# Second attention of a two-layer ViT tower: keys projected first and masked in one operation per head and chunk, queries copied by chunk, value products placed around the scores

## The chip, the cores and the metric

The kernel runs on all 8 cores of one Trainium2 chip, two images on each core, with the same weights everywhere. Nothing is exchanged between cores. The metric is the device time of one execution in microseconds (us), that of the slowest core.

## What is computed

An image becomes 36 patch tokens; two class tokens stand before them, so each image has S = 38 tokens of width 256. Then come two layers. The second layer's attention, which the change is in, is this (16 heads of 16, causal mask):

```
h = h + L0_attn(layernorm(h))                      # differential attention over heads
h = h + L0_ffn(layernorm(h))
h = h + L1_attn(layernorm(h), q_proj, k_proj, v_proj, o_proj)
h = h + L1_ffn(layernorm(h))                       # 4 experts, top 1, then a layer norm

L1_attn:  q = X q_proj^T, k = X k_proj^T, v = X v_proj^T          # per head
          attn = softmax(where(causal, q k^T / sqrt(16), -inf))
          out  = (attn v) o_proj^T
```

## The kernel before

Everything of one core (two images, T = 76 tokens) lives on the chip from start to end; only weights arrive by DMA. Features lie on the 128 partitions in EC = 2 chunks of 128, tokens along the free axis. There is no scheduler: each engine's program is written out by hand in its order, and engines wait for each other on named counters (`wait("km_ready", 2)` waits until two increments have come). What stands first in an engine's program runs first, so a wait holds up all that is behind it on that engine.

The second attention goes like this. The first layer's FFN ends in hc2T, written by VectorE (L886). TensorE projects queries (`wq1`) and keys (`wk1`) with `turned_product` (L308), two output halves (js) of two accumulating products each. The layer norm's scale is found beside that: ScalarE squares hc2T (sq2), TensorE averages (var2, L329), ScalarE takes the root (std2, L715), VectorE the reciprocal (rstd2, L894), and TensorE spreads it over the partitions (L324, r2b). It is put into the keys alone. Keys are held as km[feature, chunk, head of the half, token], which is the key multiplied by a mask that keeps the 16 features of one head, so that one product over 64 partitions yields four heads' scores. VectorE makes them in two stages: `rmask` = r2b times hmask (L902, 304 columns), then km = key times rmask for each chunk (L907, 304 columns each).

`scores(c)` (L471) multiplies a chunk's queries by its km into banks that already hold the causal mask. `values(b)` (L462) computes one image's value rows from hc2T_rep, a threefold copy of hc2T that ScalarE makes (L711). L485 brings the scale of the value rows (vscale) onto the partitions of the keys; ScalarE copies it (L721) and applies it to the first image's value rows (v1, L726). The softmax over keys: VectorE's maxima (L915) and subtractions (L918), ScalarE's exponentials (L730), then TensorE turns the probabilities (L504), multiplies them with the values (L518), VectorE divides (L943, L944), TensorE turns the result (L526), ScalarE copies it by chunk (aT1, L736), and the output product with `wo1` follows (L308, into hc3T). `add_mean` (L317) adds row means of this and other products to bank 7, which is read only at the kernel's end. `keep_warm` (L299) issues products whose result nobody reads. wo1 is centred by its row means (nm_o1) on VectorE (L891, L895, L897).

Of the kernel before, what the change touches and what calls it, by code (L numbers as in the profile page):

```python
# [72 lines left out]
def tower_kernel(nc, embed, rows_sel, const, wqkv, w0, wl1, wr, b1, w1, wo2, gamma, out):  # L73
    with ExitStack() as ctx:
# [16 lines left out]
        for name, width in CONSTS.items():  # L91
# [84 lines left out]
        rmask = sb("rmask", [P, HR, T])  # L176
# [56 lines left out]
            hc2_ready xn1_ready sq2_clear sq2_ready var2_done rstd2_ready r2b_done rmask_ready vscale_done vscale_ready  # L233
# [3 lines left out]
            mean_done xbo_ready y_done h3b_ready h3_turned h3_rows_ready y_ready key0_done query0_done key1_done query1_done eps_set std1_ready std2_ready std4_ready mean4_ready""".split()  # L237
# [12 lines left out]
        y_out = [psum[0:T, 5 + c, 0:P] for c in range(EC)]  # L250
        up_bank = bank[1], bank[2], bank[4]
# [34 lines left out]
        def _(pe):  # L286
# [147 lines left out]
            spread(bank[3][:, 0:TP], rstd1[0:T, :], ident[0:T, 0:TP]).then_inc(ev["r1b_done"], 1)  # L434
# [21 lines left out]
            spread(bank[6][:, 32:32 + T], rstd2[0:TH, :], both).then_inc(ev["r2b_done"], 1)  # L456
            turned_product(halves(bank[3]), wk1, hc2T, js=(1,)).then_inc(ev["k1_done"], 1)
            def values(b):
# [18 lines left out]
            wait("q1_copied")  # L477
# [11 lines left out]
            wait("rmask_ready")  # L489
# [32 lines left out]
            keep_warm(3)  # L522
# [4 lines left out]
            keep_warm(2)  # L527
            wait("wo1_ready")
            for j in range(EC):
# [233 lines left out]
        def _(dve):  # L763
# [15 lines left out]
            def step(ins):  # L779

                need(mark(ins))
# [408 lines left out]
```

## Time and profile before

| what | value |
|---|---|
| median of 3 runs | 63.41 us (63.22 to 63.46) |
| the profiled execution's own time | 64.23 us |
| its span, first to last instruction, slowest core (core 7) | 62.4 us (cores: 61.3 to 62.4) |
| TensorE busy, weight loads busy | 54.6 us (88%), 46.6 us (75%) |
| VectorE, ScalarE, GpSimd busy | 27.1 us, 22.7 us, 12.7 us |
| chain that ended last, by engine | TensorE 63%, VectorE 13%, DMA 13%, ScalarE 2%, issue 2% |

The rows are those of core 7, with times from the first instruction on. PE is TensorE's matmul side and PEld its weight loads, DVE VectorE, ACT ScalarE, POOL GpSimd. An fp32 matmul instruction of the kernel is two records in the trace, so `L462 x4` is one call of `values`. Records of an engine overlap a little where instructions follow each other without a wait.

### The profile page before, as it was taken

The numbers are of one execution on the slowest core, as the hardware profiler recorded it, in microseconds if no ns is written. First come the engines' busy times: TensorE is split into PE (matmuls) and PEld (weight loads), VectorE is DVE, ScalarE is ACT, GpSimd is POOL, SyncE is SP. The second block draws the span as 40 slices with busy tenths as digits, with TensorE's granted clock in tenths as the row PEclk, the third lists the DMA queues.
The fourth block names the chain that finished last, engine by engine and source line by source line (L and its number), as shares of the span: only waits on it lengthen the run. The fifth ranks groups of instructions, "written<-read, shape, count | busy, mean of one in ns | idle before, by whom it ended". The sixth has DMA issues, their size and how long they took to land.

```text
span 62.4 us, 1222 instructions; the slowest of 8 cores (61.3 to 62.4 us)
## 1 busy us (share of the span) xinstructions
PE 54.6 (88%) x466; PEld 46.6 (75%) x466; DVE 27.1 (43%) x96; ACT 22.7 (36%) x64; POOL 12.7 (20%) x37
## 2 busy tenths in 40 slices
PE   4999575989999979999999999999999999999400
PEld 3766223677988757869959769999999999999300
DVE  1000000767969923327779872579710611000560
ACT  2500000055939647337847513822430110131900
POOL 6920001747903982000002200300000000000000
PEclk9999999999999999999999999999999999999995
DMA  0897999999979999999963000000000000000001
GB/s 0 194 257 129 200 272 316 329 335 315 277 248 352 299 341 373 289 352 331 320 241 118 21 0 0 0 0 0 0 10 0 0 0 0 0 0 0 0 0 53
DMA packets 2549, 9.32 MB, mean 149 GB/s; under 512 B 452, under 2 KB 880, under 8 KB 1776
## 3 DMA queue, kind: packets, MB, share of 16 engines
q1 hardware_dynamic: 2480, 9.19, 47.8%
q10 hardware_dynamic: 64, 0.06, 0.4%
q8 instruction: 3, 0.05, 0.3%
q14 instruction: 2, 0.02, 0.1%
HBM read 9.17 MB, written 0.08 MB: 148 GB/s over the span
## 4 chain that ended last, share of the span: by engine, by line
PE 63%; DVE 13%; DMA 13%; ACT 2%; issue 2%; SPq 1%; DVEq 0%; ACTq 0%
PE psum L608 19%; DMA embed_sb<-in_embed 13%; PE psum L308 8%; PE psum L575 5%; PE psum L299 4%; PE psum L549 3%; PE psum L462 3%; PE psum L317 2%; PE psum L404 2%; DVE prod L833 2%; DVE psum L835 2%; PE psum L324 2%; PE psum L339 2%; PE psum L359 2%; SPq L266 1%
## 5 line engine op out<-in xcount | busy, mean ns | idle before, releaser
L608 PE MATMUL psum<-wide,w_sb 128*128 128x128 f32 (+1 forms) x112 | 14.6, 270 | 0.0
L608 PEld LDWEIGHTS psum<-wide,w_sb 128*128 128x128 f32 x112 | 14.0, 192 | 0.0
L299 PE MATMUL psum<-still 128*128 128x256 bf16 x50 | 8.9, 332 | 0.9 <-POOL still L1040 0.9
L299 PEld LDWEIGHTS psum<-still 128*128 128x128 bf16 x50 | 5.8, 121 | 2.5 <-POOL still L1040 0.9
L575 PE MATMUL psum<-wo_sb,wide 128*76 128x128 f32 x32 | 5.9, 274 | 0.0
L339 PE MATMUL psum<-embed_sb 128*76 128x256 f32 x12 | 3.6, 428 | 1.8 <-DMA embed_sb<-in_embed 1.8
L800 DVE BATCH_NORM_STATS2 stats<-psum 76x6 f32<-76x256 f32 x1 | 0.4, 428 | 10.1 <-PE psum L339 10.1
L339 PEld LDWEIGHTS psum<-embed_sb 128*76 128x76 f32 x12 | 1.9, 172 | 3.4 <-DMA embed_sb<-in_embed 2.7
L665 ACT ACTIVATE hc0T<-psum 128x76 f32<-128x76 f32 x2 | 0.4, 234 | 10.2 <-PE psum L350 10.2
L754 ACT ACTIVATE wide<-up_b 128x76 f32<-128x76 f32 x6 | 1.5, 264 | 7.0 <-DVE up_b L983 7.0
L983 DVE TENSOR_TENSOR up_b<-psum,b_tok 128x76 f32<-128x76 f32 x5 | 1.2, 237 | 6.4 <-PE psum L608 6.1
L308 PE MATMUL psum<-wide,wl_sb 128*128 128x128 f32 x24 | 3.6, 284 | 0.0
L575 PEld LDWEIGHTS psum<-wo_sb,wide 128*76 128x76 f32 x32 | 3.5, 148 | 0.0
L359 PE MATMUL psum<-wqkv_sb,hc0T 128*76 128x128 f32 (+1 forms) x20 | 3.0, 296 | 0.2 <-ACT hc0T L665 0.2
L308 PEld LDWEIGHTS psum<-wide,wl_sb 128*128 128x128 f32 x24 | 3.1, 191 | 0.1
L1007 DVE BATCH_NORM_STATS2 stats<-psum 76x6 f32<-76x128 f32 x2 | 0.5, 295 | 5.3 <-PE psum L575 5.3
L1099 POOL TENSOR_TENSOR vb<-v,const_sb 114x240 f32<-114x240 f32 x1 | 0.6, 615 | 10.2 <-ACT v L726 10.2
L308 PE MATMUL psum<-wide,w_sb 128*128 128x128 f32 x16 | 2.6, 295 | 0.0
L359 PEld LDWEIGHTS psum<-wqkv_sb,hc0T 128*76 128x76 f32 x20 | 2.2, 147 | 0.5 <-issue 0.3
L376 PEld LDWEIGHTS psum<-prod,const_sb 76*76 76x76 f32 x32 | 2.3, 148 | 0.4 <-DVE prod L827 0.4
L376 PE MATMUL psum<-prod,const_sb 76*76 76x64 f32 x32 | 2.4, 234 | 0.2 <-DVE prod L827 0.2
L1038 POOL TENSOR_TENSOR rstd<-var,expo 76x2 f32<-76x2 f32 (+1 forms) x2 | 1.3, 660 | 5.8 <-DVE var L957 5.3
(198 smaller groups left out, 101.3 us busy)
## 6 DMA issues: line engine op xcount, KB each, us to landing
w_sb<-in_w SPq DMA_DIRECT2D x4, 1024.0 KB, 19.6
wl_sb<-in_wl SPq DMA_DIRECT2D x1, 1024.0 KB, 11.1
wo_sb<-in_wo SPq DMA_DIRECT2D x1, 1024.0 KB, 15.5
embed_sb<-in_embed SPq DMA_DIRECT2D x3, 332.0 KB, 6.1
wqkv_sb<-in_wqkv SPq DMA_DIRECT2D x3, 256.0 KB, 9.6
w_sb<-in_w SPq DMA_DIRECT2D x1, 640.0 KB, 8.6
const_sb<-in_const SPq DMA_DIRECT2D x1, 217.5 KB, 8.6
out<-y SPq DMA_DIRECT2D x1, 80.0 KB, 1.7
```

Of the source, the lines that this page charges most:

```text
L299: mm(o, still[:, :].to_broadcast([P, P]), still[:, :].to_broadcast([P, WARM]), start=not started, stop=not started, skip_group_check=True)
L308: last = mm(dst[j], w[:, c, j * P:(j + 1) * P], x[:, c, :], start=(c == 0), stop=(c == EC - 1))
L317: last = mm(bank[7][:, 0:TP], neg_row_means[:, c:c + 1].to_broadcast([P, P]), x(c), start=False, stop=(stop and c == EC - 1))
L339: last = mm(o, patches_sb[:, c, :], tok_w_sb[:, c, :], start=(c == 0), stop=(c == PC - 1))
L359: last = mm(o, hc0T[:, c, :], wqkv_sb[:, i, c, cols], start=(c == 0), stop=(c == EC - 1))
L376: last = mm(s0[:, 0], ident[0:T, 0:T], prod0[0:T, d].rearrange("p n m -> p (n m)"), start=(k == 0), stop=(k == D0 - 1))
L462: last = mm(value_rows[b], keys, wv1[:, c, :], start=(c == 0), stop=(c == EC - 1))
L549: last = mm(unpicked[:, e, :], w1_sb[:, 0, c * NX + e, :], hc3T[:, c, :], start=(c == 0), stop=(c == EC - 1))
L575: last = mm(y_out[c], hT[:, f, 0:T], wo2_sb[:, f, c * P:(c + 1) * P], start=(f == 1), stop=(f == FC - 1), skip_group_check=True)
L608: last = mm(o[:, 0:n], w1_sb[:, f, c * NX + e, :], xm[:, e, c, 0:n], start=(k == 0), stop=(k == NX * EC - 1), skip_group_check=True)
L754: fn(hT[:, f, 0:T], x, ACT.Gelu).then_inc(ev["ff_ready"], 1)
L1038: return tt(dst, x, exponents, ALU.pow)
```

## The change

Seven edits, nearly all of them in the second attention.

1. Keys before queries: TensorE projects the first half of the keys, then var2, the second half of the keys and the first half of the queries; the second half of the queries waits for `key_copied`.
2. ScalarE copies the keys out of PSUM (key1_sb), and takes std2 ahead of the threefold copy of hc2T. VectorE no longer makes `rmask`. It makes km directly: one scalar_tensor_tensor of 76 columns per head and chunk (key times hmask column times r2b), eight in all.
3. Queries are copied by chunk, and land in two banks.
4. The first image's value product is split: its first half stands before the first scores, its second half behind the second scores, ahead of the vscale product.
5. VectorE takes maximum and subtraction chunk by chunk. ScalarE takes the first exponential ahead of v1.
6. The mean product of nm_f leaves its place ahead of the turned probabilities and takes the place of the three keep-warm products behind the value products; two more keep-warm products ahead of the output product are gone; the output product goes over the input chunks outside and the output halves inside.
7. The row means of wo1 are taken by VectorE ahead of its wait for std1, and GpSimd centres wo1. The spread of rstd1 goes to bank 6.

The diff, cut to its core:

```diff
-            turned_product(halves(bank[2]), wq1, hc2T, js=(0,), ready="hc2_ready")
+            turned_product(halves(bank[3]), wk1, hc2T, js=(0,), ready="hc2_ready")
             wait("sq2_ready")
+            wait("xn1_ready")
             variance(bank[6][0:TH, 20:21], sq2, TH).then_inc(ev["var2_done"], 1)
-            turned_product(halves(bank[2]), wq1, hc2T, js=(1,)).then_inc(ev["q1_done"], 1)
-            wait("xn1_ready")
-            turned_product(halves(bank[3]), wk1, hc2T, js=(0,))
+            turned_product(halves(bank[3]), wk1, hc2T, js=(1,)).then_inc(ev["k1_done"], 1)
+            turned_product(query_out, wq1, hc2T, js=(0,)).then_inc(ev["q1_done"], 1)
...
-            values(0).then_inc(ev["v1_done"], 1)
+            values(0, (0,))
             scores(0).then_inc(ev["s1_done"], 1)
+            wait("q1_copied", 2)
             scores(1).then_inc(ev["s1_done"], 1)
-
+            values(0, (1,)).then_inc(ev["v1_done"], 1)
             wait("keysel_ready")
...
-            wait("rmask_ready")
+            wait("km_ready", 2)
             values(1).then_inc(ev["v1_done"], 1)
...
-                    add_mean(nm_f, lambda c: xn1T[:, c, :])
                     wait("p1_ready", 1)
...
-            keep_warm(3)
+            add_mean(nm_f, lambda c: xn1T[:, c, :])
...
-            keep_warm(2)
             wait("wo1_ready")
-            for j in range(EC):
-                turned_product(wo1_out, wo1, aT1, js=(j,), ready="ot_copied").then_inc(ev["wo1_done"], 1)
+            for c in range(EC):
+                wait("ot_copied", c + 1)
+                for j in range(EC):
+                    last = mm(wo1_out[j], wo1[:, c, j * P:(j + 1) * P], aT1[:, c, :], start=(c == 0), stop=(c == EC - 1))
+                    if c == EC - 1:
+                        last.then_inc(ev["wo1_done"], 1)
...
+            wait("k1_done")
+            fn(key1_sb[:, :, :], chunks(bank[3]), ACT.Copy).then_inc(ev["key_copied"], 1)
+            for c in range(EC):
+                wait("q1_done", c + 1)
+                fn(qT[:, c, :], query_out[c][:, 0:T], ACT.Copy).then_inc(ev["q1_copied"], 1)
...
-            tt(rmask[:, :, :], bank[6][:, 32:32 + T].unsqueeze(1).to_broadcast([P, HR, T]),
-               hmask.unsqueeze(2).to_broadcast([P, HR, T]), ALU.mult).then_inc(ev["rmask_ready"], 1)
-            wait("rmask_ready")
-            wait("k1_done")
-            for c in range(EC):
-                tt(km[:, c, :, :], bank[3][:, c * TP:c * TP + T].unsqueeze(1).to_broadcast([P, HR, T]), rmask[:, :, :],
-                   ALU.mult).then_inc(ev["km_ready"], 1)
+            for c in range(EC):
+                for h in range(HR):
+                    last = stt(out=km[:, c, h, :], in0=key1_sb[:, c, :], scalar=hmask[:, h:h + 1], in1=r2b, op0=ALU.mult,
+                               op1=ALU.mult)
+                last.then_inc(ev["km_ready"], 1)
...
+            wait("nm_o1_ready")
+            for c in range(EC):
+                last = nc.gpsimd.tensor_scalar(wo1[:, c, :], wo1[:, c, :], nm_o1[:, c:c + 1], None, ALU.add)
+            last.then_inc(ev["wo1_ready"], 1)
```

The order of instructions at three places. First TensorE, from the spread of rstd2 (L324) to the second image's value product, before; L462 is `values`, L471 `scores`, L485 the vscale product:

```order
L324 MATMUL psum<-const_sb,rstd 128x76 [waits rstd2_ready]
L308 MATMUL psum<-wide,wl_sb 128x128 x2
L462 MATMUL psum<-wl_sb,hc2T_rep 114x256 [waits hc2_repeated,q1_copied]
L462 MATMUL psum<-wl_sb,hc2T_rep 114x256
L471 MATMUL psum<-km,qT 38x152 [waits km_ready]
L471 MATMUL psum<-km,qT 38x152 x3
L471 MATMUL psum<-km,qT 38x152 [waits km_ready]
L471 MATMUL psum<-km,qT 38x152 x3
L485 MATMUL psum<-rstd,keysel 114x1 [waits keysel_ready]
L485 MATMUL psum<-rstd,keysel 114x1
L462 MATMUL psum<-wl_sb,hc2T_rep 114x256 [waits rmask_ready]
```

And the same stretch of TensorE's program now, where these lines are L326, L466, L475 and L490 (`turned_product` is L310):

```order
L326 MATMUL psum<-const_sb,rstd 128x76 [waits rstd2_ready]
L310 MATMUL psum<-wide,wl_sb 128x128 [waits key_copied]
L310 MATMUL psum<-wide,wl_sb 128x128
L466 MATMUL psum<-wl_sb,hc2T_rep 114x256 [waits hc2_repeated,q1_copied]
L475 MATMUL psum<-km,qT 38x152 [waits km_ready]
L475 MATMUL psum<-km,qT 38x152 x3
L475 MATMUL psum<-km,qT 38x152 [waits km_ready,q1_copied]
L475 MATMUL psum<-km,qT 38x152 x3
L466 MATMUL psum<-wl_sb,hc2T_rep 114x256
L490 MATMUL psum<-rstd,keysel 114x1 [waits keysel_ready]
L490 MATMUL psum<-rstd,keysel 114x1
L466 MATMUL psum<-wl_sb,hc2T_rep 114x256 [waits km_ready]
```

The second half of the first value product has gone from ahead of the scores to a place between them and the vscale product, and the mean product L317, which stood right behind the last row of the first list, has gone from there.

VectorE's program at the keys and the softmax before, from the centring of wo1 on:

```order
L897 TENSOR_SCALAR wl_sb<-wl_sb,nm_o 128x256 [waits s_dve]
L897 TENSOR_SCALAR wl_sb<-wl_sb,nm_o 128x256
L902 TENSOR_TENSOR rmask<-psum,const_sb 128x304 [waits r2b_done]
L907 TENSOR_TENSOR km<-psum,rmask 128x304 [waits k1_done,rmask_ready]
L907 TENSOR_TENSOR km<-psum,rmask 128x304
L915 TENSOR_REDUCE smx<-psum 128x8 [waits s1_done] x2
L918 TENSOR_TENSOR prob<-psum,smx 128x304 [waits s_dve] x2
```

And now, from the reciprocal rstd2 on:

```order
L906 RECIPROCAL rstd<-std 102x1 [waits std2_ready,sq2_clear]
L913 SCALAR_TENSOR_TENSOR km<-key_sb,const_sb,psum 128x76 [waits r2b_done,key_copied]
L913 SCALAR_TENSOR_TENSOR km<-key_sb,const_sb,psum 128x76 x7
L921 TENSOR_REDUCE smx<-psum 128x8 [waits s1_done]
L922 TENSOR_TENSOR prob<-psum,smx 128x304 [waits s_dve]
L921 TENSOR_REDUCE smx<-psum 128x8 [waits s1_done]
```

Two stages over 304 columns have become eight instructions over 76 columns, and the two centring instructions are gone from ahead of them.

ScalarE's program before, from the threefold copy of hc2T on to the last exponential:

```order
L711 ACTIVATE hc2T_rep<-wide 128x228 x2
L715 ACTIVATE std<-psum,ln_eps 102x1 [waits var2_done]
L717 ACTIVATE qT<-psum 128x152 [waits q1_done]
L718 ACT_TABLE_LOAD
L718 ACTIVATE junk<-still 128x1
L721 ACTIVATE vscale<-psum 114x2 [waits vscale_done]
L726 ACTIVATE v<-psum,vscale 114x256 [waits v1_done,rstd2_ready,vscale_ready]
L730 ACTIVATE prob<-prob,rstd 128x304 [waits s1_sub] x2
```

And now, from std2 on; key_sb is the copy of the keys, v is v1:

```order
L718 ACTIVATE std<-psum,ln_eps 102x1 [waits var2_done]
L720 ACTIVATE hc2T_rep<-wide 128x228 x2
L724 ACTIVATE key_sb<-psum 128x152 [waits k1_done]
L727 ACTIVATE qT<-psum 128x76 [waits q1_done] x2
L728 ACT_TABLE_LOAD
L728 ACTIVATE junk<-still 128x1
L731 ACTIVATE vscale<-psum 114x2 [waits vscale_done]
L738 ACTIVATE prob<-prob,rstd 128x304 [waits s1_sub,rstd2_ready,vscale_ready]
L741 ACTIVATE v<-psum,vscale 114x256 [waits v1_done]
L738 ACTIVATE prob<-prob,rstd 128x304 [waits s1_sub]
L743 ACTIVATE pT<-psum 114x256 [waits pt_done]
```

The key copy and a second query copy are added; v1 stands between the exponentials, and the copy of vscale still stands ahead of both.

## Rows read from the trace of the kernel before

**Rows 1.** Chain that ended last, second attention: start us, us, what.
```profile
30.49 0.18 PE psum L324 x2
30.67 0.49 PE psum L308 x4
31.16 0.86 PE psum L462 x4
32.02 0.66 PE psum L471 x16
32.68 0.49 PE psum L485 x4
33.17 0.96 PE psum L462 x4
34.13 0.44 PE psum L317 x4
...
34.91 0.55 PE psum L504 x4
...
37.60 0.22 PE psum L299 x2
37.82 1.04 PE psum L308 x8
```

**Rows 2.** Timeline of VectorE, 27 to 35 us: start us, us of the group, instruction.
```profile
27.06 0.16 DVE L881 RECIPROCAL rstd<-std 76x1 f32<-76x1 f32 x1 [1.24 <-ACT std L701]
...
28.67 0.68 DVE L891 TENSOR_REDUCE nm_o<-wl_sb 128x2 f32<-128x512 f32 x1
...
30.18 0.62 DVE L897 TENSOR_SCALAR wl_sb<-wl_sb,nm_o 128x256 f32<-128x256 f32 x2
30.72 0.47 DVE L902 TENSOR_TENSOR rmask<-psum,const_sb 128x304 f32<-128x304 f32 x1
31.27 0.86 DVE L907 TENSOR_TENSOR km<-psum,rmask 128x304 f32<-128x304 f32 x2
32.49 0.86 DVE L915 TENSOR_REDUCE smx<-psum 128x8 f32<-128x304 f32 x2 [0.36 <-PE psum L471]
33.26 0.84 DVE L918 TENSOR_TENSOR prob<-psum,smx 128x304 f32<-128x304 f32 x2
```

**Rows 3.** Duration of one L907: ns least/median/most, first and last start.
```profile
L907 DVE TENSOR_TENSOR km<-psum,rmask x2: 465/470/474, 31.3 to 31.7; 128x304 f32<-128x304 f32 x2
```

**Rows 4.** The scalar_tensor_tensor L872 in VectorE's timeline.
```profile
23.97 0.50 DVE L872 SCALAR_TENSOR_TENSOR wide<-aT_sb,lnwb_s,psum 128x76 f32<-128x76 f32 x2 [0.79 <-PE psum L417]
```

**Rows 5.** Duration of one L872.
```profile
L872 DVE SCALAR_TENSOR_TENSOR wide<-aT_sb,lnwb_s,psum x2: 287/290/294, 24.0 to 24.2; 128x76 f32<-128x76 f32 x2
```

**Rows 6.** Timeline of ScalarE, 28.7 to 34.9 us.
```profile
28.80 0.66 ACT L711 ACTIVATE hc2T_rep<-wide 128x228 f32<-128x228 f32 x2
29.53 0.26 ACT L715 ACTIVATE std<-psum,ln_eps 102x1 f32<-102x1 f32 x1
30.08 0.30 ACT L717 ACTIVATE qT<-psum 128x152 f32<-128x152 f32 x1 [0.29 <-PE psum L308]
30.39 1.28 ACT L718 ACT_TABLE_LOAD   x1
...
33.20 0.17 ACT L721 ACTIVATE vscale<-psum 114x2 f32<-114x2 f32 x1 [1.31 <-PE psum L485]
33.41 0.48 ACT L726 ACTIVATE v<-psum,vscale 114x256 f32<-114x256 f32 x1
33.78 0.98 ACT L730 ACTIVATE prob<-prob,rstd 128x304 f32<-128x304 f32 x2
```

**Rows 7.** ScalarE's second copy of the turned output.
```profile
37.64 0.23 ACT L736 ACTIVATE wide<-psum 128x76 f32<-128x76 f32 x1 [0.21 <-PE psum L526]
```

**Rows 8.** Timeline of GpSimd, 15 to 35 us.
```profile
15.86 1.27 POOL L1075 TENSOR_TENSOR w_sb<-w_sb 128x512 f32<-128x512 f32 x1
...
34.03 0.61 POOL L1099 TENSOR_TENSOR vb<-v,const_sb 114x240 f32<-114x240 f32 x1 [10.19 <-ACT v L726]
```

**Rows 9.** The page's slices: granted clock of TensorE in tenths of full speed.
```profile
PEclk9999999999999999999999999999999999999995
```

More of the change, by code:

```diff
@@ L175, in tower_kernel @@
         rstd2 = sb("rstd2", [P, 1])
-        rmask = sb("rmask", [P, HR, T])
+        key1_sb = sb("key1_sb", [P, EC, T])
         hc2T_rep = sb("hc2T_rep", [P, EC, GB, KT, S])
@@ L433, in _ @@
             wait("hb0_ready")
-            spread(bank[3][:, 0:TP], rstd1[0:T, :], ident[0:T, 0:TP]).then_inc(ev["r1b_done"], 1)
+            spread(r1b, rstd1[0:T, :], ident[0:T, 0:TP]).then_inc(ev["r1b_done"], 1)
             wait("bf16_ready")
@@ L446, in _, with values @@
             pe.wait_ge(d_l1, 16)
-            turned_product(halves(bank[2]), wq1, hc2T, js=(0,), ready="hc2_ready")
+            turned_product(halves(bank[3]), wk1, hc2T, js=(0,), ready="hc2_ready")
             wait("sq2_ready")
+            wait("xn1_ready")
             variance(bank[6][0:TH, 20:21], sq2, TH).then_inc(ev["var2_done"], 1)
-            turned_product(halves(bank[2]), wq1, hc2T, js=(1,)).then_inc(ev["q1_done"], 1)
-            wait("xn1_ready")
-            turned_product(halves(bank[3]), wk1, hc2T, js=(0,))
+            turned_product(halves(bank[3]), wk1, hc2T, js=(1,)).then_inc(ev["k1_done"], 1)
+            turned_product(query_out, wq1, hc2T, js=(0,)).then_inc(ev["q1_done"], 1)
             wait("rstd2_ready")
             both = ident.rearrange("p (b k) -> p b k", b=GB)[0:TH, :, 0:S]
-            spread(bank[6][:, 32:32 + T], rstd2[0:TH, :], both).then_inc(ev["r2b_done"], 1)
-            turned_product(halves(bank[3]), wk1, hc2T, js=(1,)).then_inc(ev["k1_done"], 1)
-            def values(b):
-                for c in range(EC):
+            spread(r2b, rstd2[0:TH, :], both).then_inc(ev["r2b_done"], 1)
+            wait("key_copied")
+            turned_product(query_out, wq1, hc2T, js=(1,)).then_inc(ev["q1_done"], 1)
+            def values(b, cs=range(EC)):
+                for c in cs:
                     keys = hc2T_rep[:, c, b, :, :].rearrange("p j k -> p (j k)")
@@ L709, in _ @@
             last.then_inc(ev["sq2_ready"], 1)
+            wait("var2_done")
+            fn(std2[0:TH, :], bank[6][0:TH, 20:21], ACT.Sqrt, bias=ln_eps[0:TH, 0:1]).then_inc(ev["std2_ready"], 1)
             for c in range(EC):
@@ L713, in _ @@
             last.then_inc(ev["hc2_repeated"], 1)
-            wait("var2_done")
-            fn(std2[0:TH, :], bank[6][0:TH, 20:21], ACT.Sqrt, bias=ln_eps[0:TH, 0:1]).then_inc(ev["std2_ready"], 1)
-            wait("q1_done")
-            fn(qT[:, :, :], chunks(bank[2]), ACT.Copy).then_inc(ev["q1_copied"], 1)
+            wait("k1_done")
[3 more added lines that the diff above has]
+                fn(qT[:, c, :], query_out[c][:, 0:T], ACT.Copy).then_inc(ev["q1_copied"], 1)
             fn(junk[:, 0:1], still[:, 0:1], ACT.Exp)
@@ L723, in _ @@
             wait("rstd2_ready")
-            wait("v1_done")
-            fn(v1[:, :], value_rows[0], ACT.Copy, scale=vscale[:, 0:1]).then_inc(ev["v1_copied"], 1)
             for c in range(EC):
@@ L730, in _ @@
                 fn(x, x, ACT.Exp, scale=rstd2[:, :]).then_inc(ev["p1_ready"], 1)
+                if c == 0:
+                    wait("v1_done")
+                    fn(v1[:, :], value_rows[0], ACT.Copy, scale=vscale[:, 0:1]).then_inc(ev["v1_copied"], 1)
             wait("pt_done", 2)
@@ L879, in _ @@
             wait("hc1_ready", EC)
+            dve.wait_ge(d_l1, 16)
+            step(red(nm_o1[:, :], wo1, AX, ALU.add))
+            ts(nm_o1[:, :], nm_o1[:, :], -1.0 / E, None, ALU.mult).then_inc(ev["nm_o1_ready"], 1)
             wait("std1_ready")
@@ L883, in _ @@
             wait("ffn_copied")
[L884 removed]
+            step(tt(ffn_r[:, :, :], ffn_sb[:, :, :], over_chunks(r1b[:, 0:T]), ALU.mult))
             for c in range(EC):
                 tt(hc2T[:, c, 0:T], ffn_r[:, c, :], hc1T[:, c, 0:T], ALU.add).then_inc(ev["hc2_ready"], 1)
[L887 to L891 removed]
+            tt(xn1T[:, :, 0:T], hc1T[:, :, 0:T], over_chunks(r1b[:, 0:T]), ALU.mult).then_inc(ev["xn1_ready"], 1)
             wait("sq2_clear")
```

24 lines of the change are left out of this document (8 added, 16 removed).

## The prediction

> **What bounds the kernel now.** I read the chain that ended last first. In the second attention it is almost all TensorE: spread of rstd2 until 30.67, second half of the keys until 31.16, first value product until 32.02, scores until 32.68, vscale product until 33.17, second value product until 34.13, a mean product until 34.57 [rows 1]. The reader is to see that these pieces join without a gap: up to 34.57 TensorE waits for nobody. Then the chain has one small hole: the turned probabilities of the second half follow from 34.91 [rows 1], behind ScalarE's last exponential, which ends at 33.78 + 0.98 = 34.76 [rows 6]. So TensorE's own work (34.57) and the branch through ScalarE (34.76) lie 0.2 us apart, and either can set the end. From there VectorE and TensorE take turns until the turned output is there at 37.60, two keep-warm products add 0.22 and the output product takes 1.04 [rows 1].
>
> The second view is each side engine's timeline. VectorE makes the keys in two stages: rmask starts at 30.72, km of both chunks is done at 31.27 + 0.86 = 32.13 [rows 2]. TensorE comes to the first scores at 32.02 [rows 1], so chunk 0 (done about 31.74) is early, and chunk 1 is there 0.2 us ahead of its half of the scores. VectorE is thus almost on the path, but not on it. ScalarE copies vscale at 33.20, 0.03 after TensorE's product, then v1, then both exponentials: 1.56 us from 33.20 to 34.76 [rows 6].
>
> **Keys.** Eight scalar_tensor_tensor of 76 columns take the place of three operations of 304 columns. What does one cost behind another? The nearest row has the same form, an SBUF tensor, a column as scalar, a PSUM tensor, 128x76: two of them take 0.50 us [rows 4] and one 0.29 [rows 5], so the second starts 0.50 - 0.29 = 0.21 after the first. They overlap by 0.08, as the two km operations do: 0.86 - 0.47 = 0.39 apart [rows 2, 3]. Starting at 30.72 as rmask did, chunk 0 is done after 3 x 0.21 + 0.29 = 0.92, at 31.64 (0.1 earlier than before), and chunk 1 after 7 x 0.21 + 0.29 = 1.76, at 32.48. That is 0.35 later than 32.13. The bounds: the 0.39 spacing scaled by columns alone, 0.39 x 76 / 304 = 0.10, gives 0.99 us and 31.71; no overlap at all, 8 x 0.29, gives 2.32 us and 33.04. I take 0.21, since its form is the same.
>
> The Trainium skill ("VectorE: DVE Perf Modes", the TRN2 errata on a fixed latency per instruction) prices a PSUM source at 120 cycles plus columns and an SBUF source at 58 plus columns, at 0.96 GHz, and warns that many small tiles pay the fixed part each. By that an estimate for one of these is 0.204 us or 0.14 us; the first gives this sum again, the second puts chunk 1 at about 31.99 and the kernel at some 63.5.
>
> **What starts the keys.** The spread of rstd2 ends at 30.67 as before [rows 1], since the first half of the queries stands ahead of it where the first half of the keys stood. The key copy is new. ScalarE's queue is std2 at 29.53, 0.26, the threefold copy, 0.66, the key copy, 0.30 by the query copy [rows 6]: 30.75 end to end, 30.56 with the overlap between ACTIVATEs taken as the 0.095 of the threefold copies. So it lies beside the spread, or costs 0.1 at most. Taking std2 first gains nothing: the threefold copy had ended at 29.46 before std2 began [rows 6]. The second half of the queries waits for this copy, but TensorE then meets the keys anyway. The table load, 1.28 us [rows 6], moves to about 31.5 and ends near 32.8, hidden behind the scores with a full us to spare.
>
> **TensorE around the scores.** Half a value product, 0.43, runs from 31.16 to about 31.6; scores of chunk 0 from 31.69 to about 32.05. Then TensorE stands until chunk 1's keys at 32.48. A half of the scores from a standing start takes some 0.5: the first half began by 32.02 and VectorE could start on it at 32.49 [rows 1, 2]. So the scores end at 33.00, where they ended at 32.68: **+0.32**. Behind them now stands the other half of the value product, half of 0.86 to 0.96, 0.45 [rows 1]: **+0.45**. The vscale product is therefore done at 33.00 + 0.45 + 0.49 = 33.94, not 33.17: **+0.77**.
>
> **Softmax.** Everything on ScalarE is queued behind the vscale copy, which waits for that product. The first exponential could have had its input at about 33.35 (VectorE's first maximum and subtraction now follow each other from 32.40), but it sits behind the copy. From the copy on ScalarE does the same three operations in another order, 1.56 us [rows 6]. So the last exponential ends at 34.76 + 0.77 = 35.53. VectorE's second subtraction is done near 34.2 and is no bound. TensorE's own side: 33.94 + 0.96 = 34.90, earlier than 35.53, so taking away the mean product (0.44 [rows 1]) earns nothing here. GpSimd's value mask needs v1: it started 0.14 after v1's end (33.89 to 34.03 [rows 6, 8]) and with its small second part is done 0.9 after v1's end; v1 now ends near 35.1, so 36.0, while the turned probabilities end at 35.46 + 0.77 = 36.2. Beside the path, by 0.2 us.
>
> **The tail.** The mean product, 0.44, replaces three keep-warm products (0.33 by the 0.22 for two [rows 1]) while VectorE divides: hidden. The two keep-warm products ahead of the output product stood on the path: **-0.22**. The output product starts with chunk 0 for both halves, 0.5 us of work, while ScalarE copies chunk 1, until 37.87 [rows 7], 0.27 after the turned output at 37.60: the wait that stretched 1.04 from the 1.00 of a free run is gone, **-0.02 to -0.1**, I take 0.02. Together **-0.24**.
>
> **wo1.** Row sums 0.68 fit into the 1.24 us in which VectorE waited for std1 [rows 2]. GpSimd's two operations have together the 512 columns of L1075, 1.27 us [rows 8], from about 26.7 to 28.0, and are wanted at 37.6: nothing. The 0.62 of centring that VectorE loses ended at 30.80, just where rmask starts [rows 2]: 0.02 at most.
>
> **Sum.** 0.32 + 0.45 - 0.24 = +0.53 us on the profiled execution: 64.23 + 0.53 = 64.76. That execution lies 0.82 above the median of the runs, 63.41, so the median becomes 63.94; I say **63.9**.
>
> **The rivals.**
>
> *The eight small operations stream better* (not slower, the other side). TensorE reaches the second scores at about 31.16 + 0.43 + 0.33 = 31.92. If chunk 1's keys are there by 31.87, that is at a spacing of at most (31.87 - 30.72 - 0.29) / 7 = 0.12, TensorE never stands: its work up to the vscale product is only reordered, the sum is 31.16 + 0.43 + 0.66 + 0.43 + 0.49 = 33.17 as before, and only the tail's 0.24 is left: 63.17. For it speak the 0.10 of scaling by columns, against it rows 4 and 5. Chance 0.14. Spacings between 0.12 and 0.18 give 63.2 to 63.7: 0.14.
>
> *They do not overlap.* At 0.29 each chunk 1 comes at 33.04, 0.56 later still: 0.53 + 0.56 = +1.09, 64.50. Against it: both pairs in the trace overlap by 0.08 [rows 2 to 5]. Chance 0.07. The Trainium skill ("VectorE: DVE Perf Modes", The DRAIN you can't avoid) says that the next operation does not start until the pipeline is empty, which taken strictly is this case; the trace's starts before the end speak against that reading.
>
> *The clock falls.* TensorE stands twice for about 0.4 us and five keep-warm products are gone. The granted clock is full in all slices but the last, when TensorE has stopped [rows 9]. At the lower level of 1.2 GHz every us of TensorE's work takes two; one us of it would give 64.9. Chance 0.03.
>
> The forecast, spacing 0.18 to 0.24 and a tail between -0.2 and -0.35, has 0.62; by itself it spans 63.6 to 64.2.
>
> **How the numbers follow.** About 0.5%, 0.32 us, is what a measurement of this kernel can tell from no change. Slower by more: most of the forecast's cases (0.55), no overlap (0.07), clock (0.03), a little of the middle (0.03): 0.68. Within: the rest of the forecast (0.07), most of the middle (0.11) and part of the better stream (0.06): 0.24. Faster: the rest of that stream, 0.08, if the stream is free and the tail gives 0.33 or more. The range leaves out the better stream's lower part and the case without overlap: 63.3 to 64.4.
>
> **What would show it.** In the profile after: eight km operations starting 0.21 apart, from 30.7 in this execution's time, done 1.76 later; TensorE idle about 0.4 us between the two halves of the scores, released by km; the vscale copy about 0.8 later than now against the spread of rstd2 (30.67), with the first exponential right behind it though its input was ready 0.7 before; the output product 0.06 or less behind the turned output. It is wrong if km is done within 1.2 us, if ScalarE's key copy comes after the spread by more than 0.1, or if GpSimd's value mask ends last ahead of the value products.

## Result and the profile after

The changed kernel is slower: 64.50 us median (64.40 to 64.62, 4 runs) against 63.44 for the kernel before in the same series, ratio 1.0141, 95% interval 1.0107 to 1.0175. The forecast was slower, 63.9 with a range to 64.4. The direction and the main mechanism held; the size was about half of what came. 1.0141 times 63.41 is 64.30, inside the range; the median of the changed kernel's own runs, 64.50, lies 0.1 above the range's end.

The time until the first products depends on when the patches arrive, and that differs from core to core and run to run. What comes behind it repeats within 0.05 us between the cores of one execution, but for a core in some of them (in the kernel before core 1 has 49.33, in e1 cores 0 and 5 have 50.87 and 50.22, in e11 core 4 has 49.34). So I compare a stage: from the start of VectorE's first statistics to the end of its last instruction. In VectorE's timeline of the kernel before, on core 7, the stage is 59.86 + 0.48 - 11.18 = 49.16:

```profile
11.18 0.43 DVE L800 BATCH_NORM_STATS2 stats<-psum 76x6 f32<-76x256 f32 x1 [10.11 <-PE psum L339]
...
59.86 0.48 DVE L1019 SCALAR_TENSOR_TENSOR y<-yg,rstd,h_rows 76x256 f32<-76x256 f32 x1
```

And after, again on core 7:

```profile
10.35 0.43 DVE L811 BATCH_NORM_STATS2 stats<-psum 76x6 f32<-76x256 f32 x1 [9.30 <-PE psum L341]
...
60.25 0.48 DVE L1023 SCALAR_TENSOR_TENSOR y<-yg,rstd,h_rows 76x256 f32<-76x256 f32 x1
```

That is 60.73 - 10.35 = 50.38, so the change costs **1.22 us** of the chain. The two profiled executions differ by only 64.62 - 64.23 = 0.39, since this one's statistics began 0.83 earlier (10.35 against 11.18). The page's clock row after reads

```profile
PEclk9999999999999999999999999999999999999999
```

so on this core the granted clock did not fall with five keep-warm products gone. The chain that ended last after, from the spread of rstd2 on (compare [rows 1]):

```profile
29.67 0.19 PE psum L326 x2
...
29.96 0.29 DVE km L913
30.25 0.17 issue
30.42 1.52 DVE km L913 x7
31.94 0.40 DVE smx L921
...
33.25 0.48 DVE prob L922
33.73 0.53 ACT prob L738
34.27 0.36 ACT v L741
34.63 0.45 ACT prob L738
...
35.12 0.65 PE psum L508 x4
35.77 1.15 PE psum L522 x24
36.92 0.64 PE psum L319 x4
37.56 0.12 PE psum L530
...
37.70 0.24 ACT wide L747
37.95 0.14 issue
38.08 1.13 PE psum L535 x8
```

Where TensorE alone stood before, the keys on VectorE stand now, with a piece called issue behind the first of them; and ScalarE's copy L747 stands ahead of the output product L535. The page names VectorE's subtraction (L922, ended 33.73) as what released the first exponential (33.73). That is a coincidence of two ends, as the timeline of the same stretch shows: vscale's copy (33.51, and the next operation 0.21 behind it) comes out at the same 33.72, and the exponential needs only the first subtraction, done at 32.36 + 0.47 = 32.83.

```profile
31.18 0.47 PE L475 MATMUL psum<-km,qT 64*38 64x152 f32 x8 [0.26 <-DVE km L913]
32.08 0.47 PE L475 MATMUL psum<-km,qT 64*38 64x152 f32 x8 [0.44 <-DVE km L913]
32.36 0.47 DVE L922 TENSOR_TENSOR prob<-psum,smx 128x304 f32<-128x304 f32 x1
32.48 0.69 PE L466 MATMUL psum<-wl_sb,hc2T_rep 128*114 128x256 f32 x2
33.01 0.47 PE L490 MATMUL psum<-rstd,keysel 102*114 102x1 f32 x4
33.51 0.17 ACT L731 ACTIVATE vscale<-psum 114x2 f32<-114x2 f32 x1 [1.24 <-PE psum L490]
33.72 0.55 ACT L738 ACTIVATE prob<-prob,rstd 128x304 f32<-128x304 f32 x1
34.17 0.46 ACT L741 ACTIVATE v<-psum,vscale 114x256 f32<-114x256 f32 x1
34.53 0.54 ACT L738 ACTIVATE prob<-prob,rstd 128x304 f32<-128x304 f32 x1
```

TensorE stands 0.26 and 0.44 us before its halves of the scores; then half a value product and the vscale product come, and only then ScalarE's queue moves.

For all kernels of the study, us from the stage's start on core 7 (each is a row's end, or start for the vscale copy, less the start of the first statistics). Each line is one profiled execution. The lines shown with the experiments below are those of that execution's slowest core, so their times do not count from core 7's start.

| kernel | keys done | scores end | vscale copy | last exponential ends | hc3T done | stage |
|---|---|---|---|---|---|---|
| before | 20.95 | 21.50 | 22.02 | 23.58 | 27.96 | 49.16 |
| changed | 21.59 | 22.20 | 23.16 | 24.72 | 29.13 | 50.38 |
| e1 two stages | 20.88 | 21.49 | 22.45 | 24.01 | 28.43 | 49.68 |
| e2 whole values | 21.55 | 22.17 | 22.69 | 24.25 | 28.66 | 49.91 |
| e3 exponential first | 21.58 | 22.19 | 23.15 | 24.27 | 28.80 | 50.05 |
| e4 mean moved | 21.57 | 22.32 | 23.27 | 24.83 | 28.98 | 50.23 |
| e5 three memsets | 21.32 | 21.94 | 22.90 | 24.45 | 28.87 | 50.12 |
| e6 wo1 later | 21.49 | 22.10 | 23.06 | 24.62 | 29.04 | 50.29 |
| e7 tail on before | 20.94 | 21.49 | 22.01 | 23.57 | 27.72 | 48.97 |
| e8 combined | 20.82 | 21.43 | 20.39 | 23.49 | 27.87 | 49.12 |
| e9 three undone | 20.90 | 21.63 | 22.16 | 23.91 | 28.06 | 49.30 |
| e10 swapped copies | 20.82 | 21.43 | 20.39 | 23.48 | 27.75 | 49.00 |
| e11 tail as changed | 20.92 | 21.49 | 22.01 | 23.56 | 27.99 | 49.23 |
| e12 | 21.27 | 21.80 | 22.32 | 23.88 | 28.03 | 49.28 |

The loss of 1.22 is +0.70 by the scores' end, +0.44 between there and the vscale copy, 0.00 to the last exponential, and +0.08 behind it (0.03 of that until hc3T is done, 0.05 behind). The timed ratios of e1 to e4 have intervals that overlap with that of the changed kernel, so what the single parts cost is read from the stages, and not from the times.

### The profile page after: what moved, and what is told of

Its sections match the earlier page's. It is cut to its first block, busy times and chain, and to the rows that moved or that the text cites. A ratio compares the mean times of both kernels' runs of the same rounds, so it can differ in the third digit from the quotient of the medians.

```text
span 62.8 us, 1221 instructions; the slowest of 8 cores (62.1 to 62.8 us)
## 1 busy us (share of the span) xinstructions
PE 54.2 (86%) x461; PEld 45.8 (73%) x461; DVE 27.4 (44%) x99; ACT 23.0 (37%) x66; POOL 14.5 (23%) x39
## 4 chain that ended last, share of the span: by engine, by line
PE 60%; DVE 17%; DMA 10%; ACT 5%; issue 3%; SPq 1%; DVEq 0%; ACTq 0%
PE psum L615 19%; DMA embed_sb<-in_embed 10%; PE psum L310 5%; PE psum L582 5%; PE psum L301 4%; PE psum L341 3%; PE psum L556 3%; DVE km L913 3%; PE psum L319 3%; PE psum L406 2%; DVE prod L844 2%; DVE psum L846 2%; PE psum L522 2%; PE psum L326 2%; PE psum L535 2%
## 5 line engine op out<-in xcount | busy, mean ns | idle before, releaser
L301 PE MATMUL psum<-still 128*128 128x256 bf16 x45 | 7.8, 330 | 0.9 <-POOL still L1044 0.9
L301 PEld LDWEIGHTS psum<-still 128*128 128x128 bf16 x45 | 5.3, 121 | 2.4 <-POOL still L1044 0.9
L310 PE MATMUL psum<-wide,w_sb 128*128 128x128 f32 x16 | 2.6, 295 | 0.0
L1103 POOL TENSOR_SCALAR wl_sb<-wl_sb,nm_o 128x256 f32<-128x256 f32 x2 | 1.8, 923 | 3.1 <-DVE nm_o L893 3.1
L310 PE MATMUL psum<-wide,wl_sb 128*128 128x128 f32 x16 | 2.5, 291 | 0.0
L1084 POOL TENSOR_TENSOR prodv<-amix,v 76x256 f32<-76x256 f32 x3 | 1.8, 626 | 2.6 <-DVE amix L858 2.6
```

What stands on the lines that cost most here:

```text
L301: mm(o, still[:, :].to_broadcast([P, P]), still[:, :].to_broadcast([P, WARM]), start=not started, stop=not started, skip_group_check=True)
L310: last = mm(dst[j], w[:, c, j * P:(j + 1) * P], x[:, c, :], start=(c == 0), stop=(c == EC - 1))
L1084: tt(prodv[0:T, m, :].rearrange("p (n e) -> p n e", n=H0), amix[0:T, :, m].unsqueeze(2).to_broadcast([T, H0, V0]), v0[0:T, m * V0:(m + 1) ...
L1103: last = nc.gpsimd.tensor_scalar(wo1[:, c, :], wo1[:, c, :], nm_o1[:, c:c + 1], None, ALU.add)
```

## Experiments

### e1: keys masked in two stages

```diff
+            step(tt(rmask[:, :, :], r2b.unsqueeze(1).to_broadcast([P, HR, T]),
+                    hmask.unsqueeze(2).to_broadcast([P, HR, T]), ALU.mult))
             wait("key_copied")
             for c in range(EC):
-                for h in range(HR):
-                    last = stt(out=km[:, c, h, :], in0=key1_sb[:, c, :], scalar=hmask[:, h:h + 1], in1=r2b, op0=ALU.mult,
-                               op1=ALU.mult)
-                last.then_inc(ev["km_ready"], 1)
+                tt(km[:, c, :, :], key1_sb[:, c, :].unsqueeze(1).to_broadcast([P, HR, T]), rmask[:, :, :],
+                   ALU.mult).then_inc(ev["km_ready"], 1)
```

> The changed kernel with the keys masked in two stages again (rmask over 304 columns, then two products of the copied keys with rmask). Stage counted: from VectorE's first statistics to the end of its last instruction, 49.16 us before, 50.38 us changed. Theory A (the eight small operations hold the second scores back): km done about 31.4 instead of 31.94, second scores end about 32.0 instead of 32.55, so the stage falls by 0.5 to 0.6 to 49.8 to 49.9. Rival B (the loss is the value half behind the scores, the keys hardly matter): it falls by 0.1 at most.

Stage 49.68, 0.70 less than changed; ratio to before 1.0109, 1.0037 to 1.0181. VectorE's timeline of e1:

```profile
30.70 0.47 DVE L911 TENSOR_TENSOR rmask<-psum,const_sb 128x304 f32<-128x304 f32 x1 [0.65 <-PE psum L327]
31.21 0.86 DVE L915 TENSOR_TENSOR km<-key_sb,rmask 128x304 f32<-128x304 f32 x2
```

Three long operations take 1.37 us from start to end where eight short ones took 30.42 + 1.52 - 29.96 = 1.98. Theory A holds, with 0.1 more than it said. The 0.70 is not the price of the splitting alone: the eight operations have a pause of 0.25 in them (e5), 0.36 is left for the splitting, and the first operation starts 0.09 earlier in e1 (19.52 us of the stage against 19.61). e1 shows no such pause; its first operation is itself 0.47 long, and whether that hides it was not tested. The lines are those of core 0, where the stage was 50.87: TensorE's granted clock was 0.66 there from 21 to 26 us, ahead of the attention, and full from 26 us on. The table's 49.68 is of core 7, which had no such loss.

### e2: the value product whole

```diff
-            values(0, (0,))
+            values(0).then_inc(ev["v1_done"], 1)
...
-            values(0, (1,)).then_inc(ev["v1_done"], 1)
```

> The changed kernel with the first image's whole value product ahead of the first scores. Theory A (TensorE stands between the halves of the scores anyway, so the half product behind them is pure loss for the vscale product): second scores end as in the changed kernel, vscale product and all behind it 0.44 earlier, stage 49.9 to 50.0. Rival B (the product only changes places, the scores come later by as much): stage within 0.1 of 50.38.

The scores end where they did (22.17), the vscale copy starts 0.47 earlier, stage 49.91; ratio 1.0098, 1.0067 to 1.0129. Theory A holds.

### e3: the first exponential ahead of vscale

```diff
-            wait("vscale_done")
-            fn(vscale[:, :], value_scale, ACT.Copy).then_inc(ev["vscale_ready"], 1)
...
                 if c == 0:
+                    wait("vscale_done")
+                    fn(vscale[:, :], value_scale, ACT.Copy).then_inc(ev["vscale_ready"], 1)
```

> The changed kernel with ScalarE's copy of vscale put behind the first exponential, ahead of v1. Theory A (ScalarE's queue holds the exponentials behind the vscale product): first exponential at about 32.9 instead of 33.72, last one ends about 34.65 instead of 35.07, gain 0.3 to 0.43, the lesser if VectorE's copies and value masks come next; stage 49.95 to 50.1. Rival B (the exponentials follow VectorE's softmax, as the chain that ended last names it, with its second subtraction ending at 33.73): gain under 0.1.

Stage 50.05, 0.33 less; the timed ratio, 1.0140 (1.0095 to 1.0186), does not tell it from the changed kernel. The first exponential starts 0.81 earlier against the stage (22.56 against 23.37), released by VectorE's first subtraction. So it was ScalarE's queue that held it in the changed kernel and not VectorE's softmax, and theory A holds:

```profile
33.17 0.55 ACT L735 ACTIVATE prob<-prob,rstd 128x304 f32<-128x304 f32 x1 [0.64 <-DVE prob L922]
```

The last one ends 0.45 earlier. Part of that gain stops at the next engine, as VectorE's and TensorE's timelines of e3 show:

```profile
34.72 0.47 DVE L930 SCALAR_TENSOR_TENSOR vb<-psum,vscale,const_sb 114x240 f32<-114x240 f32 x1 [0.75 <-PE psum L466]
35.25 0.41 DVE L936 COPY pT<-psum 114x256 f32<-114x256 f32 x1
```

```profile
35.80 1.04 PE L522 MATMUL psum<-vb,pT 114*64 114x51 f32 x24 [0.22 <-DVE pT L936]
```

### e4 and e11: the mean product and the tail

e4 moves the mean product away from behind the value products:

```diff
             scores(0).then_inc(ev["s1_done"], 1)
+            add_mean(nm_f, lambda c: xn1T[:, c, :])
...
-            add_mean(nm_f, lambda c: xn1T[:, c, :])
             on_flat = ...
```

> The changed kernel with the mean product of nm_f put between the two halves of the scores, where TensorE stands, and nothing in its place ahead of the turned output. Theory A (behind the value products it delays the first turned chunk, whose copy then holds the output product): first copy about 0.35 earlier, output product starts right behind the second turned chunk, gain 0.1 to 0.15, stage 50.23 to 50.28. Rival B (the output product's start is set by the second turned chunk, so nothing moves): gain under 0.03. Rival C (the mean product delays the second scores by filling the stand too long): loss up to 0.1.

Stage 50.23, 0.15 less, so theory A holds, though the second scores end 0.12 later (rival C has a part: the mean product takes 0.44, as long as TensorE stood there); behind the last exponential 25.40 us pass, 0.26 less than the changed kernel's 25.66 (before: 25.58). Ratio 1.0150, 1.0112 to 1.0189. e11 is the counterpart on the kernel before, with the output product over chunks outside:

```diff
-            keep_warm(3)
+            add_mean(nm_f, lambda c: xn1T[:, c, :])
...
-            keep_warm(2)
...
-            for j in range(EC):
-                turned_product(wo1_out, wo1, aT1, js=(j,), ready="ot_copied").then_inc(ev["wo1_done"], 1)
+            for c in range(EC):
+                wait("ot_copied", c + 1)
+                for j in range(EC):
+                    last = mm(wo1_out[j], wo1[:, c, j * P:(j + 1) * P], aT1[:, c, :], start=(c == 0), stop=(c == EC - 1))
```

> The kernel before with the tail exactly as the change has it and nothing else: mean product of nm_f behind the value products, no keep-warm products there or ahead of the output product, output product over chunks outside. The prediction's term for this was -0.24. Theory from the trace (the mean product delays the first turned chunk and its copy by 0.3 us, which eats the gain): stage 49.15 to 49.25 against 49.16 before. Rival (the prediction's term): stage 48.9 to 48.95.

Stage 49.23; ratio 1.001, 0.9966 to 1.0055. The tail as changed gains nothing, it costs 0.07, as the theory said. TensorE's and ScalarE's timelines of the changed kernel:

```profile
36.85 0.71 PE L319 MATMUL psum<-wide,nm_f 128*128 128x128 f32 x4
37.39 0.52 PE L530 MATMUL psum<-const_sb,on 128*128 128x128 f32 x2
38.08 1.13 PE L535 MATMUL psum<-wide,wl_sb 128*128 128x128 f32 x8 [0.17 <-ACT wide L747]
```

```profile
37.70 0.48 ACT L747 ACTIVATE wide<-psum 128x76 f32<-128x76 f32 x2 [1.73 <-PE psum L530]
```

The first half of the output was ready to be turned at 36.65 + 0.31 = 36.96, but the mean product kept TensorE until 37.4. Its copy starts at 37.70, where it started 0.45 before the second one in the kernel before (37.19 and 37.64 in its timeline), and the output product now waits for that first copy.

The order over chunks has a price of its own, behind hc3T. In the kernel before, the first half of hc3T starts 0.45 ahead of the second; with the chunks outside both halves of the output product end late, and the two follow each other. VectorE's timelines before and after:

```profile
38.45 0.24 DVE L949 TENSOR_TENSOR hc3T<-psum,wide 128x76 f32<-128x76 f32 x1 [1.23 <-PE psum L308]
38.90 0.24 DVE L949 TENSOR_TENSOR hc3T<-psum,wide 128x76 f32<-128x76 f32 x1 [0.21 <-PE psum L308]
```

```profile
39.02 0.46 DVE L953 TENSOR_TENSOR hc3T<-psum,wide 128x76 f32<-128x76 f32 x2 [1.50 <-PE psum L535]
```

From hc3T's end to the stage's end 21.20 us pass in the kernel before, and 21.24 to 21.25 in every kernel with the new order. The difference is there in all thirteen of them; that the late first half makes it is argued, no run puts the order alone.

### e5: three memsets ahead of the keys

```diff
+            for i in range(3):
+                nc.vector.memset(pad[:, i:i + 1], 0.0)
             wait("key_copied")
```

> The changed kernel with three one-column memsets of an unused tile on VectorE between the reciprocal rstd2 and the wait for the keys, where VectorE is idle. In the changed kernel the second key operation starts 0.46 us after the first, the others 0.21 apart. Theory A (the pause belongs to the place in VectorE's instruction stream, such as a refill of instructions): it moves to other instructions or goes away, so the first to second start 0.21 apart, stage 50.1 to 50.38. Theory B (it belongs to the first operation behind the wait): it stays at 0.46 between first and second, stage 50.38.

Stage 50.12, 0.26 less, with three instructions more (50.11 or 50.12 on all eight cores; e5 and e6 were timed once each, so they have no ratio). VectorE's timeline:

```profile
29.14 0.07 DVE L911 MEMSET pad<- 128x1 f32 x2
29.57 0.06 DVE L911 MEMSET pad<- 128x1 f32 x1 [0.36 <-issue]
29.91 1.73 DVE L916 SCALAR_TENSOR_TENSOR km<-key_sb,const_sb,psum 128x76 f32<-128x76 f32 x8 [0.29 <-PE psum L327]
```

The eight operations now follow each other without a gap, (1.73 - 0.29) / 7 = 0.206 apart, and the pause lies between the second and third memset, 0.36 long, where VectorE had nothing to do. So theory A holds, and 0.26 us of the loss were a pause that belongs to a place in VectorE's instruction stream and not to the operation. On core 7 it is there too, 0.15 to 0.17 long and between the same two operations, in e2, e3, e4 and e6, whose VectorE programs are the same as the changed kernel's. What makes it is not shown. The trace has the transfers of instructions as well, and on core 7 of the changed kernel none is under way from 19.6 to 32.4 us, so the engine did not wait at 30.25 for one in flight.

### e6: wo1 on GpSimd later

```diff
             wait("nm_o1_ready")
+            wait("xn1_ready")
```

> The changed kernel with GpSimd's two operations on wo1 held back until VectorE has written xn1, so that they do not run beside VectorE's two additions hc2. Theory A (GpSimd reading SBUF holds the first addition, which has two SBUF inputs): the two additions take 0.38 us instead of 0.46, hc2 is done 0.08 earlier and the stage is 50.30. Theory B (the 0.08 is something else): they still take 0.46, stage 50.38.

Theory A holds: 0.39 for the two additions, stage 50.29. In VectorE's timelines of the changed kernel and of e6, and GpSimd's of the changed kernel:

```profile
27.25 0.46 DVE L900 TENSOR_TENSOR wide<-ffn_r,wide 128x76 f32<-128x76 f32 x2
```

```profile
27.14 0.39 DVE L900 TENSOR_TENSOR wide<-ffn_r,wide 128x76 f32<-128x76 f32 x2
```

```profile
26.10 1.83 POOL L1103 TENSOR_SCALAR wl_sb<-wl_sb,nm_o 128x256 f32<-128x256 f32 x2 [3.08 <-DVE nm_o L893]
```

The Trainium skill ("SBUF — State Buffer", Who interferes with whom) says that a VectorE instruction with two SBUF inputs contends with a GpSimd instruction that reads SBUF; the rows agree, 0.08 us. It is the first of the two additions that is longer, 316 ns on core 7 of the changed kernel against 230 to 238 in e6:

```profile
L900 DVE TENSOR_TENSOR wide<-ffn_r,wide x2: 224/270/316, 27.3 to 27.5; 128x76 f32<-128x76 f32 x2
```

The second took 224 ns, no longer than in e6, though GpSimd was at work until 27.93; why is not shown.

### e7 and e8: towards a better kernel

e7 is the kernel before with a mended tail: no keep-warm products around the turned output, output product over chunks outside, and

```diff
                 nc.tensor.transpose(mixed_turned[c], ...)
+                if c == 0:
+                    add_mean(nm_f, lambda c: xn1T[:, c, :])
```

> The kernel before with the tail part of the change alone, mended: no keep-warm products around the turned output, the mean product of nm_f between the two transpositions of the output, output product over chunks outside. Stage before 49.16. Theory A (keep-warm products on the path are pure loss, and the mean product fits while VectorE divides the second half): 48.90 to 49.0, time 0.2 to 0.3 below the kernel before. Rival B (the mean product delays the second transposition or the first copy): 49.05 or more. Rival C (fewer keep-warm products lower the clock): granted clock below 1 behind 37 us and a longer expert stage.

Stage 48.97 (48.93 to 48.98 on the eight cores), so theory A holds: hc3T is done 0.24 earlier (27.72 against 27.96), and 0.05 of it is lost behind. The median is 63.34 us, ratio 0.9969, 0.9943 to 0.9995: the only kernel here whose timed ratio lies below 1 with its whole interval, by 0.3%. The granted clock stayed at 0.9 or more in every slice. e8 puts the lessons into the changed kernel: e1's keys, e6's wait, e7's place for the mean product, ScalarE's table load behind the vscale copy, and on TensorE the vscale product ahead of the scores and both value products behind them:

```diff
-            values(0, (0,))
...
-            scores(0).then_inc(ev["s1_done"], 1)
-            wait("q1_copied", 2)
-            scores(1).then_inc(ev["s1_done"], 1)
-            values(0, (1,)).then_inc(ev["v1_done"], 1)
...
+            scores(0).then_inc(ev["s1_done"], 1)
+            wait("q1_copied", 2)
+            scores(1).then_inc(ev["s1_done"], 1)
+            wait("vscale_ready")
+            values(0).then_inc(ev["v1_done"], 1)
```

> The changed kernel with what the first runs point to: keys masked in two stages, vscale product ahead of the scores and its copy ahead of the table load, both value products behind the scores, mean product between the two transpositions of the output, GpSimd's wo1 after xn1. Theory (the path is then scores, VectorE's softmax by chunk, last exponential): scores end 21.5 us after the stage's start, last exponential ends at 23.5 instead of 24.72 (before: 23.58), stage 48.8 to 49.0 against 49.16 before and 50.38 changed. Rival (TensorE's value products, now all behind the scores, become the bound, or VectorE's value mask behind them): last value products at 23.4 or later and stage 49.1 or more.

The last exponential ends at 23.49 as the theory said, but the stage is 49.12 (ratio 0.9986, 0.9950 to 1.0022). The rival came, in its second form: with all value products behind the scores, VectorE's value mask is late, and its copy with it.

```profile
33.83 0.47 DVE L932 SCALAR_TENSOR_TENSOR vb<-psum,vscale,const_sb 114x240 f32<-114x240 f32 x1 [0.49 <-PE psum L467]
34.35 0.41 DVE L938 COPY pT<-psum 114x256 f32<-114x256 f32 x1
34.90 1.04 PE L523 MATMUL psum<-vb,pT 114*64 114x51 f32 x24 [0.28 <-DVE pT L938]
```

### e9: three parts undone at once

The keys of e1, the value product of e2 and the mean product of e7, all in the changed kernel; of these the last edit reads there

```diff
-            add_mean(nm_f, lambda c: xn1T[:, c, :])
...
+                if c == 0:
+                    add_mean(nm_f, lambda c: xn1T[:, c, :])
```

> The changed kernel with three parts undone at once: keys masked in two stages, whole value product ahead of the scores, mean product between the two transpositions of the output. Theory (these three are the whole loss, and keys first, key copy, query copies, softmax by chunk and wo1 on GpSimd cost nothing): scores end 21.5 us after the stage's start, last exponential at 23.58 as before, stage 48.9 to 49.0 against 50.38 changed and 49.16 before. Rival (one of the parts that remain costs too): stage 49.1 or more.

Stage 49.30, so the rival holds: the other parts are not free. Ratio 1.0005, 0.9958 to 1.0052. The vscale copy comes 0.14 later than in the kernel before (22.16 against 22.02): the second half of the queries waits for the key copy, whose end is 30.53 + 0.29 = 30.82, and TensorE is the bound again here. No run takes this wait away, so that it makes the 0.14 is read from the timeline and not shown by an experiment; the same holds for the 0.19 that follows. And from the vscale copy to the last exponential's end 1.75 us pass instead of 1.56, by the order of ScalarE's program:

```profile
33.63 0.17 ACT L732 ACTIVATE vscale<-psum 114x2 f32<-114x2 f32 x1 [0.26 <-PE psum L490]
34.01 0.55 ACT L739 ACTIVATE prob<-prob,rstd 128x304 f32<-128x304 f32 x1 [0.21 <-DVE prob L923]
34.46 0.46 ACT L742 ACTIVATE v<-psum,vscale 114x256 f32<-114x256 f32 x1
```

v1, ahead of both exponentials, used to fill the wait for the first subtraction; now ScalarE waits 0.21 and v1 stands between the exponentials. 0.14 + 0.19 less the mended tail's 0.19 (23.58 to 49.16 is 25.58, here 25.39) gives the 0.14 above 49.16.

### e10 and e12

e10 lets ScalarE and VectorE trade the first two copies of the turned probabilities in e8; ScalarE's side (VectorE's is its mirror):

```diff
-            wait("pt_done", 2)
-            fn(pT[:, PT0:PT1, :], turned[1][0:KR, :].rearrange("p (g n) -> p g n", g=PT1 - PT0),
+            wait("pt_done", 1)
+            fn(pT[:, 0:PT0, :], turned[0][0:KR, :].rearrange("p (g n) -> p g n", g=PT0),
                ACT.Copy).then_inc(ev["pt_act"], 1)
```

> The combined kernel of the last runs (stage 49.11) with ScalarE and VectorE trading the first two copies of the turned probabilities. Theory (VectorE's value mask, 33.83 to 34.43 on the core shown, holds its first copy to 34.35 to 34.76 and with it the value products, which TensorE starts 0.53 after its last weight load): value products start 0.15 to 0.2 earlier, stage 48.9 to 48.97. Rival (the second and third copies, now both on VectorE, come too late): stage stays at 49.1 or above.

Stage 49.00, 0.12 less than e8: above the theory's range by 0.03 and below the rival's 49.1. It has no timed ratio, so only the stage can be compared. e12 is e7 with wo1's row sums ahead of the wait for std1 and GpSimd's centring behind xn1:

```diff
+            step(red(nm_o1[:, :], wo1, AX, ALU.add))
+            ts(nm_o1[:, :], nm_o1[:, :], -1.0 / E, None, ALU.mult).then_inc(ev["nm_o1_ready"], 1)
             wait("std1_ready")
...
+            wait("nm_o1_ready")
+            wait("xn1_ready")
+            for c in range(EC):
+                last = nc.gpsimd.tensor_scalar(wo1[:, c, :], wo1[:, c, :], nm_o1[:, c:c + 1], None, ALU.add)
```

> The kernel before with the mended tail (mean product between the two transpositions of the output, no keep-warm products around it, output product over chunks outside) and wo1's row sums ahead of the wait for std1 with GpSimd's centring behind xn1. The first alone gave a stage of 48.93 to 48.98 us, the second took 0.08 us off ahead of the spread of rstd2 in the changed kernel. Theory (both add up): stage 48.85 to 48.92 against 49.16 before, median 0.2 to 0.3 below the kernel before. Rival (the earlier start is absorbed by TensorE's queue ahead of the scores): stage 48.93 to 48.98.

Neither: stage 49.28, ratio 1.0010, 0.9985 to 1.0035. The gain of 0.07 is there ahead of the keys, but VectorE then pauses between rmask and km:

```profile
29.74 0.47 DVE L902 TENSOR_TENSOR rmask<-psum,const_sb 128x304 f32<-128x304 f32 x1 [0.65 <-PE psum L324]
30.71 0.86 DVE L907 TENSOR_TENSOR km<-psum,rmask 128x304 f32<-128x304 f32 x2 [0.50 <-DVE rmask L902]
```

rmask ended at 30.21 and TensorE's keys at 29.54 + 0.65 = 30.19, and e1's same two steps are 0.04 apart. GpSimd's two operations on wo1 had ended at 29.83, ahead of rmask's end, so they did not hold it. It looks like the pause of e5, but no run moved it here, so that is argued only.

## Why the prediction was right in direction and half in size

**The spacing of the short operations** was right: 0.21 forecast, 0.206 measured. The rivals with 0.12 and 0.29 fell; each operation started 0.08 before the record of the one ahead of it ended.

**The keys' end** was mis-sized: 1.76 us after their start forecast, 1.98 measured. The 0.22 more is the pause behind the first operation (0.46 from first to second start instead of 0.21), which e5 moved away, less 0.03 by the spacing of the seven. The start was 0.07 late in the stage against rmask's (19.61 and 19.54). The key copy, to which the prediction gave up to 0.1, had ended 0.24 before the start (29.72 against 29.96) and is not the cause; the cause stays open.

**The scores**: +0.32 forecast at their end, +0.70 measured: 0.22 by the keys' length, 0.07 by their start, and 0.09 since the scores end 0.61 after the last key where 0.52 was reckoned. TensorE began 0.14 after that key (32.08 against 31.94). It has two waits there, which may be why; no run takes one away.

**The value half**: +0.45 forecast, +0.44 measured, and e2 gave 0.47 back. **The softmax**: 1.56 forecast and measured, held by ScalarE's queue (e3). Together +1.14 at the last exponential where +0.77 was forecast; the vscale copy is as much later, 0.37 more than forecast.

**The tail failed.** The step was that the mean product is "hidden" where three keep-warm products stood, "while VectorE divides", and that two keep-warm products come off the path: -0.24. Measured +0.08, and +0.07 alone (e11). The sign named for it, an output product 0.06 or less behind the turned output, did not come: it started 0.40 behind (38.08 against 37.68). The mean product takes 0.11 more than what it replaced, and it stands ahead of the first turned chunk, whose copy the reordered output product needs first. I had taken only the second chunk's copy for the path. Placed between the two transpositions, it gives the forecast gain of 0.24 at hc3T, of which 0.19 is left at the end of the stage (e7). The 0.05 behind hc3T had no term in the sum.

**What was costed at nothing**: wo1 on GpSimd cost 0.08 through VectorE's two additions (e6), with 0.06 given back ahead of them by rstd1, whose reciprocal started 0.03 after std1's end (26.14) instead of 0.09: hc2 was done at 17.36 and 17.34 us of the stage. GpSimd took 1.83 us for the two operations, not the 1.27 taken from a tensor_tensor of as many columns. The key copy cost 0.14 once TensorE was the bound again (e9, read from its timeline), where 0 to 0.1 was said.

**What the number owes to luck.** The stage grew by 1.22 where the sum said 0.53: 0.38 by the scores, -0.01 by the value half, 0.32 by the tail. Both large misses went the same way. Without the pause, for which the prediction had no term, the loss would have been 0.96, still nearly twice the sum. That the ratio carried to 63.41 us lies inside the range is owed to the range's width, since the forecast case by itself ended at 64.2. And the 64.50 reckoned for the rival without overlap is the measured median only by chance: its spacing of 0.29 did not come.

## What to carry to other kernels

Before splitting an operation, multiply its start-to-start spacing by the count: eight of 76 columns took 1.73 us where three of 304 took 1.37. When work is moved behind a late input on an in-order engine, look for what is queued behind it elsewhere: half a value product of 0.44 us cost 0.44 (e2 gave 0.47 back), since ScalarE's exponentials stood behind a tiny copy that waited for the product after it. When the first of two chunks becomes the one that starts the consumer, the filler ahead of that chunk is on the path, whatever it hid before.

## What was not expected of the hardware

VectorE paused 0.17 us (0.25 in start-to-start) between the same two instructions, with nothing in the profile to wait for, in all eight cores of the changed kernel alike and in four more kernels with the same VectorE program; three memsets ahead moved it into idle time, where it was 0.36 long, and made the stage 0.26 us shorter. A change of a few instructions can so be worth a quarter of a us by place alone.
